# Laying out the intermediate tables of a three-layer graph network pair by pair, two rows to a partition

## The edit

Row order inside a pair changes in all four tables: partition p now holds the rows 2p and 2p+1 of the pair's block, so one partition's part of a plain transfer is one contiguous piece of 2 KB (p, q) or 1 KB (z, y) instead of two pieces of 1 KB or 512 B. The bytes are the same. Node n is therefore found in row (n & ~255) | ((n & 127) << 1) | ((n >> 7) & 1), and the gather indices of layers 1 and 2 are put through this once, in ten integer passes on VectorE before layer 0 starts (`rows_of_pairs`); the indices into x stay as they are. In layer 2 one transfer loads the y rows of two triples, 1 KB for each partition and tile, into one of two buffers, and waits for the triple that lies three back from the first of the two instead of four; its buffers move to memory of their own. The x loads and the output stores of layer 2 are not changed. The branch for unsorted input (`general`) follows suit and is not run here.

```diff
@@ -221,15 +223,16 @@
         hid_lo = [sb(f"hid_lo{i}", [P, 2, PAIR], FP32R) for i in range(2)]
         p_out = [t[:, :].rearrange("p (j f) -> p j f", j=2) for t in stored_rows]
         q_out = [part(2, H) for i in range(SLOTS)]
-        q_part = [part(2, H) for i in range(2)]
         z_out = [part(2, D) for i in range(SLOTS)]
         y_out = [part(2, D) for i in range(SLOTS)]
         distance = [part(2, P) for i in range(2)]
         triple_distance = [part(2 * SHARED, P) for i in range(2)]
         triple_select = [part(2 * SHARED, P) for i in range(2)]
-        triple_own, triple_out, triple_x, y_plus_sums = (
+        two_triples_own = [part(3, 2 * D) for i in range(2)]
+        triple_own = [two_triples_own[i // 2][:, :, (i % 2) * D:(i % 2 + 1) * D] for i in range(SLOTS)]
+        triple_out, triple_x, y_plus_sums = (
             [t.rearrange("p (j f) -> p j f", j=4)[:, 0:3, :] for t in flat]
-            for flat in ([t[:, :] for t in loaded_rows], [t[:, :] for t in stored_rows],
+            for flat in ([t[:, :] for t in stored_rows],
                          [t.rearrange("p a b -> p (a b)") for t in q_out],
                          [t.rearrange("p a b -> p (a b)") for t in agg]))
         triple_rows_in = [t.rearrange("p a b -> p (a b)")[:, 0:SHARED * D].rearrange("p (j f) -> p j f", j=SHARED)
...
@@ -362,6 +367,14 @@
         def pair_rows(table, s):
 
             return table[bass.ds(s.n * PAIR, PAIR), :].rearrange("(j p) f -> p j f", p=P)
+
+        def pair_major(table, s):
+
+            return table[bass.ds(s.n * PAIR, PAIR), :].rearrange("(p j) f -> p j f", j=2)
+
+        def pair_major_tile(table, k, j):
+
+            return table.rearrange("(k p j) f -> k j p f", p=P, j=2)[bass.ds(k, 1), j].rearrange("a p f -> (a p) f")
 
         def triple_rows(table, s):
 
...
@@ -461,8 +468,8 @@
                 if t.live():
                     sp.wait_ge(L0.rows_ready, t.n + 1)
                     sp.sem_inc(sp_may_load, 1)
-                    sp.dma_start(pair_rows(p_dram, t), p_out[t.slot][:, :, :]).then_inc(L0.stored[t.slot], 16)
-                    sp.dma_start(pair_rows(q_dram, t), q_out[t.slot][:, :, :]).then_inc(L0.stored[t.slot], 16)
+                    sp.dma_start(pair_major(p_dram, t), p_out[t.slot][:, :, :]).then_inc(L0.stored[t.slot], 16)
+                    sp.dma_start(pair_major(q_dram, t), q_out[t.slot][:, :, :]).then_inc(L0.stored[t.slot], 16)
 
             sp.wait_ge(flag_set, 1)
             general(0)
...
@@ -472,13 +479,17 @@
             general(1)
 
             def layer1_transfers(s):
-                load_own(L1, q_dram, H, s, L1.agg_ready)
+                if s.live():
+                    if s.has(SLOTS):
+                        sp.wait_ge(L1.agg_ready, s.back(SLOTS).n + 1)
+                        sp.sem_inc(sp_may_load, 1)
+                    sp.dma_start(own[s.slot], pair_major(q_dram, s)).then_inc(L1.own_loaded[s.slot], 16)
                 t = s.back(8)
                 if t.live():
                     sp.wait_ge(L1.rows_ready, t.n + 1)
                     sp.sem_inc(sp_may_load, 1)
-                    sp.dma_start(pair_rows(z_dram, t), z_out[t.slot][:, :, :]).then_inc(L1.stored[t.slot], 16)
-                    sp.dma_start(pair_rows(y_dram, t), y_out[t.slot][:, :, :]).then_inc(L1.stored[t.slot], 16)
+                    sp.dma_start(pair_major(z_dram, t), z_out[t.slot][:, :, :]).then_inc(L1.stored[t.slot], 16)
+                    sp.dma_start(pair_major(y_dram, t), y_out[t.slot][:, :, :]).then_inc(L1.stored[t.slot], 16)
             pipeline(sp, layer1_transfers, PAIRS, 8, rounds=3)
 
             all_stored(sp, L1.stored, 2 * SLOT_USES)
...
@@ -487,11 +498,18 @@
             def layer2_loads(s):
                 if s.live():
                     if s.has(SLOTS):
-                        sp.wait_ge(L2.y_added, s.back(SLOTS).n + 1)
                         sp.wait_ge(L2.x_added, s.back(SLOTS).n + 1)
                         sp.sem_inc(sp_may_load, 1)
-                    sp.dma_start(triple_own[s.slot], triple_rows(y_dram, s)).then_inc(L2.own_loaded[s.slot], 16)
                     sp.dma_start(triple_x[s.slot], triple_rows(x, s)).then_inc(L2.x_loaded[s.slot], 16)
+                    if s.slot % 2 == 0:
+                        if s.has(SLOTS):
+                            sp.wait_ge(L2.y_added, s.back(SLOTS - 1).n + 1)
+                            sp.sem_inc(sp_may_load, 1)
+                        two = s.use * (SLOTS // 2) + s.slot // 2
+                        y_pairs = y_dram.rearrange("(j r) f -> r j f", j=3)[bass.ds(two * PAIR, PAIR), :, :]
+                        sp.dma_start(two_triples_own[s.slot // 2].rearrange("p j (i f) -> p j i f", i=2),
+                                     y_pairs.rearrange("(p i) j f -> p j i f", i=2)
+                                     ).then_inc(L2.two_loaded[s.slot // 2], 16)
             sp.wait_ge(padding_stored, 16)
             pipeline(sp, layer2_loads, TRIPLES, 0)
             all_stored(sp, L2.stored, TRIPLE_USES)
...
@@ -784,6 +802,14 @@
             dve.wait_ge(const_made, 1)
             dve.tensor_scalar(ident[:, :], iota_row[:, :], iota_col[:, 0:1], None, op0=ALU.is_equal
                               ).then_inc(const_made, 1)
+            def rows_of_pairs(to, nodes, part_of, then):
+
+                dve.tensor_scalar(part_of, nodes, P - 1, 1, op0=ALU.bitwise_and, op1=ALU.logical_shift_left)
+                then(dve.tensor_scalar(to, nodes, 7, 1, op0=ALU.logical_shift_right, op1=ALU.bitwise_and))
+                then(dve.tensor_tensor(part_of, part_of, to, ALU.bitwise_or))
+                then(dve.tensor_scalar(to, nodes, 8, 8, op0=ALU.logical_shift_right, op1=ALU.logical_shift_left))
+                then(dve.tensor_tensor(to, to, part_of, ALU.bitwise_or))
+
             done = [0]
 
             def own_step(ins):
...
@@ -895,9 +921,11 @@
             dve.tensor_scalar(shared_i[:, :], shared_t[:, :], -1.0, None, op0=ALU.add)
             own_step(dve.tensor_scalar(shared_empty[:, :], shared_t[:, :], 0.0, -float(SENTINEL), op0=ALU.is_equal,
                                        op1=ALU.mult))
-            dve.tensor_scalar(triple_index[:, :].rearrange("p (s j) -> p j s", j=SHARED),
-                              merged_i[:, :].rearrange("p (j s) -> p j s", j=SHARED), 7, None,
-                              op0=ALU.logical_shift_right)
+            own_step(dve.tensor_scalar(merged_i[:, :], merged_i[:, :], 7, None, op0=ALU.logical_shift_right))
+            rows_of_pairs(triple_index[:, :].rearrange("p (s j) -> p j s", j=SHARED),
+                          merged_i[:, :].rearrange("p (j s) -> p j s", j=SHARED),
+                          index_part[:, 0:n_own].rearrange("p (j s) -> p j s", j=SHARED), own_step)
+            rows_of_pairs(pair_index[:, :], slot_index[:, :], index_part[:, :], own_step)
             own_step(dve.tensor_scalar(shared_i[:, :], shared_i[:, :], P - 1, None, op0=ALU.bitwise_and))
             blocks = triple_node[:, :].rearrange("p (s b) -> p b s", b=2 * SHARED)
             dve.tensor_copy(blocks[:, 0:SHARED, :], slot_node[:, 0:n_own].rearrange("p (j s) -> p j s", j=SHARED))
...
@@ -1002,7 +1033,7 @@
                     return
                 if s.has(SLOTS):
                     dve.wait_ge(L1.gathered[s.slot], s.use * 32)
-                dve.tensor_copy(gather_at[s.slot][:, 0:2], slot_index[:, bass.ds(s.n * 2, 2)]
+                dve.tensor_copy(gather_at[s.slot][:, 0:2], pair_index[:, bass.ds(s.n * 2, 2)]
                                 ).then_inc(L1.index_copied, 1)
 
             def nbr_lo_part(layer, s, tiles, width):
...
@@ -1175,7 +1206,7 @@
                         dve.wait_ge(L2.rows_ready, s.back(2).n + 1)
                     dve.tensor_tensor(x_plus_b2[s.half], b2_held.rearrange("p (a f) -> p a f", a=1)
                                       .to_broadcast([P, 3, D]), triple_x[s.slot], ALU.add).then_inc(L2.x_added, 1)
-                    dve.wait_ge(L2.own_loaded[s.slot], (s.use + 1) * 16)
+                    dve.wait_ge(L2.two_loaded[s.slot // 2], (s.use + 1) * 16)
                     dve.wait_ge(L2.summed, s.n + 1)
                     for j in range(3):
                         last = dve.scalar_tensor_tensor(y_plus_sums[s.half][:, j, :],
```

More of the change, by code:

```diff
@@ L184, in build @@
         shared_keys = sb("shared_keys", [TP, SHARED * SHARED_CHUNKS, P])
+        pair_index = sb("pair_index", [P, TILES], I32)
         triple_index = sb("triple_index", [P, TRIPLES * SHARED], I32)
@@ L189, in build @@
         shared_i, merged_i = (t.bitcast(I32) for t in spare[2:4])
+        index_part = layer_mem[:, 4096 + 4 * SHARED_FROM:4096 + 4 * SHARED_FROM + TILES].bitcast(I32)
         faults = sb("faults", [P, 8])
@@ L260, in build @@
         ge_put_at = sb("ge_put_at", [EP, 1], I32)
+        ge_part_at = sb("ge_part_at", [EP, 1], I32)
         ge_dst = sb("ge_dst", [EP, 1])
@@ L338, in __init__ @@
                     self.x_loaded = sems("x_in_loaded")
```

(21 more changed lines are left out.)

## The computation

```python
deg = segment_sum(ones, dst);  inv_deg = where(deg > 0, 1 / max(deg, 1), 0)
def sage(h, w_self, w_neigh, b):
    agg = segment_sum(h[src], dst) * inv_deg
    return h @ w_self + agg @ w_neigh + b
h = maximum(layernorm(x), 0)                    # x: [100000, 128]
h = relu(sage(h, ws0, wn0, b0))                 # 128 -> 256
h = relu(sage(h, ws1, wn1, b1))                 # 256 -> 256
out = x + sage(h, ws2, wn2, b2)                 # 256 -> 128
```

## Baseline

| | |
|---|---|
| time, median of 3 runs | 4406.74 us (4403.51 to 4408.93) |
| profiled execution, its own time | 4402.29 us |
| its span | 4399.9 us |
| granted TensorE clock, mean | 0.914 |
| busy: PE, DVE, ACT, POOL | 81%, 81%, 69%, 51% |
| HBM read, written | 451.43 MB, 360.72 MB |
| one VectorE pass of 128x512 (line 1140) | 0.69 us |

### Its profile

The page is one execution under the profiler, slowest core; times in us unless marked ns, Lnnn a source line. Parts: engine busy times, 40 slices in busy tenths (PEclk is TensorE's granted clock), DMA queues, the critical chain, the costliest instruction groups (busy, mean ns, idle before and its releaser), DMA issues. The chain is left out here.

```text
span 4399.9 us, 111303 instructions
## 1 busy us (share of the span) xinstructions
PE 3578.2 (81%) x22512; PEld 3214.9 (73%) x22512; DVE 3577.9 (81%) x12587; ACT 3017.4 (69%) x7987; POOL 2261.0 (51%) x2514
## 2 busy tenths in 40 slices
PE   0099999999999999999968888778777865666566
PEld 0089999999999999999967777777777755555555
DVE  7899999999999999999957676667676656666666
ACT  0088888888888888888756666666666656666666
POOL 0144444444444444444356555555555556666665
PEclk9999999999999999999999999999999976555655
DMA  1044444444444444444456667666666667777777
GB/s 48 13 130 141 142 144 142 141 144 144 141 143 144 141 141 144 143 140 143 137 167 191 193 190 200 187 197 194 191 193 193 194 197 217 220 219 218 219 218 207
DMA packets 1040429, 726.89 MB, mean 165 GB/s; under 512 B 102859, under 2 KB 1012307, under 8 KB 1040303
## 3 DMA queue, kind: packets, MB, share of 16 engines
q1 hardware_dynamic: 854418, 569.79, 42.9%
q0 software_dynamic: 80384, 104.91, 9.6%
q10 hardware_dynamic: 105600, 51.92, 4.0%
HBM read 451.43 MB, written 360.72 MB: 185 GB/s over the span
## 5 line engine op out<-in xcount | busy, mean ns | idle before, releaser
L576 POOL DMA_INDIRECT loaded_rows<-in_x,gather_at x784 | 861.5, 1099 | 1029.9 <-ACT h_nbr L670 889.0
L1247 PE MATMUL ps_out<-w_hi,hid_hi 128*128 128x512 f32 (+1 forms) x3136 | 1107.1, 353 | 260.3 <-issue 96.1
L590 POOL DMA_INDIRECT layer_mem<-p_rows,gather_at x784 | 786.5, 1003 | 583.5 <-issue 226.5
L1247 PE MATMUL ps_out<-w_lo,hid_hi 128*128 128x512 f32 (+1 forms) x3136 | 1061.9, 339 | 0.0
L1247 PE MATMUL ps_out<-w_hi,hid_lo 128*128 128x512 f32 (+1 forms) x3136 | 1056.4, 337 | 0.0
L1247 PEld LDWEIGHTS ps_out<-w_hi,hid_hi 128*128 128x128 f32 x3136 | 597.0, 190 | 406.8 <-issue 254.2
L603 POOL DMA_INDIRECT layer_mem<-z_rows,gather_at x528 | 525.6, 995 | 323.4 <-issue 152.7
L1247 PEld LDWEIGHTS ps_out<-w_hi,hid_lo 128*128 128x128 f32 x3136 | 597.5, 191 | 64.2
L1247 PEld LDWEIGHTS ps_out<-w_lo,hid_hi 128*128 128x128 f32 x3136 | 598.9, 191 | 50.2
L1140 DVE SCALAR_TENSOR_TENSOR hid_lo<-ps_out,hid_hi 128x512 fp32r<-128x512 f32 x392 | 270.3, 690 | 402.2 <-ACT hid_hi L748 342.2
L759 ACT ACTIVATE layer_mem<-iota_row,triple_node 128x128 f32<-128x128 f32 x1056 | 349.4, 391 | 259.4 <-issue 168.5
(11 more groups left out here) (159 smaller groups left out, 8970.6 us busy)
## 6 DMA issues: line engine op xcount, KB each, us to landing
p_rows<-stored_rows SPq DMA_DIRECT2D x392, 256.0 KB, 2.2
q_rows<-layer_mem SPq DMA_DIRECT2D x392, 256.0 KB, 2.7
loaded_rows<-q_rows SPq DMA_DIRECT2D x392, 256.0 KB
loaded_rows<-y_rows SPq DMA_DIRECT2D x264, 192.0 KB
layer_mem<-in_x SPq DMA_DIRECT2D x264, 192.0 KB
out_rows<-stored_rows ACTq DMA_DIRECT2D x264, 192.0 KB
loaded_rows<-in_x SPq DMA_DIRECT2D x392, 128.0 KB
z_rows<-layer_mem SPq DMA_DIRECT2D x392, 128.0 KB
```

Of the source, the lines that this page charges most:

```text
L576: pool.indirect_dma_start(raw[s.slot][:, 2 + j, :], None, table, bass.IndirectOffsetOnAxis(gather_at[s.slot][:, j:j + 1], axis=0), bounds_ ...
L590: pool.indirect_dma_start(rows_in[s.slot][:, j, 0:width], None, table, bass.IndirectOffsetOnAxis(gather_at[s.slot][:, j:j + 1], axis=0), b ...
L1247: ins = nc.tensor.matmul(o, a, b, start=n == 0, stop=n == len(terms) - 1)
```

## On the chip

The edit hardly moved the run time (+0.31%).

The changed kernel takes 4420.32 us (median of 11 runs, 4414.80 to 4423.38) against 4405.17 us for the kernel before beside it (4403.51 to 4408.93): a ratio of 1.0031, 95% interval 1.0021 to 1.0040. It is slower by 0.3%, where 96 us had been expected to go.

What follows compares the result with a forecast made beforehand. It took layer 0 as bound by VectorE, layer 1 as held by late transfers in a ring of waits, layer 2 as closest to DMA. 9 - 80 - 25 = -96 us gave 4310 us, range 4180 to 4420.

Steps and rivals of the forecast that it cites:

- 9 us lost in the start-up: Before layer 0: ten small VectorE index passes, priced at the 0.69 us of a 128x512 pass, add about 9 us.
- 80 us won in layer 1: Layer 1: half of ScalarE's 134.4 us y-store wait goes, scaled to 70 us, plus 10 us from the DMA engines.
- 25 us in layer 2: Layer 2: 192 of 1152 plain pieces per triple go, which might give 3% of 830 us, 25 us.
- Slower: Whole kernel: the outcome that the change makes it slower, given 0.12; its strongest way makes about 4442 us.
- layer 0 was bound by VectorE: Layer 0: VectorE sets the time, busy 1924.86 of 1960 us, with DMA engines busy 0.45 of the time.
- it could not lose: Layer 0: larger p and q store pieces can give nothing; the sum has no term for the layer beyond start-up.
- it is the transfers that are late: Layer 1: SyncE hardly waits for computed rows, 12.6 us, so the transfers are what comes late.
- a DMA share of 0.76 means a layer near its DMA bound: Layer 2: it is the layer closest to DMA, at a share of 0.76 and 219 GB/s.
- The y load's shorter lead: Layer 2, slower case: 384 KB y loads with only two buffers come late, adding 0.1 us to each of 264 triples.
- a packet costs nearly by its bytes: DMA packets: 34.8 ns at 647 B and 26.4 ns at 492 B, almost no fixed part, so engine time falls little.
- a gain in latency: Layer 1: shorter latency and earlier issue of transfers bring the gain, about half of the 134.4 us wait, scaled to 70 us.

## Review

### Why the prediction was wrong

The forecast was 4310 us, 9 us lost in the start-up, 80 us won in layer 1 and 25 us in layer 2. Measured were 4420 us against 4405: 6 us lost in the start-up, 18 us lost in layer 0, 7 us won in layer 1, nothing in layer 2. In the traces, 96 us to be won became 18 us lost: of these 114 us layer 1 has 73, layer 2 has 26, layer 0 has 18, and the start-up gave 3 back. Slower had been given 0.12.

**The main cause of the slowdown is not in the transfers: the change's new index table moved the tiles behind it.** (That nothing made up for it is the matter of layers 1 and 2 below.) It takes 3168 bytes a partition ahead of the tiles that hold the matmul operands of layer 0. With two unused tiles of that size in the old kernel, and nothing else changed, layer 0 took 2031.3 us, the changed kernel's 2030.4, and the time rose by 0.38% (0.26 to 0.51). With the table behind all other tiles, layer 0 of the changed kernel took 2015.6 us, against 2012.5 before, and the time was 1.0003 of before (0.9993 to 1.0012). The 512-column products took 394 to 396 ns with the shift and 389 to 392 ns without it. In the steady part a pair of tiles took 5.067 us without the shift and 5.107 us with it, whatever the pieces of the stores; 392 pairs at 0.040 us are 16 of the 18 us. The stores' larger pieces have at most a small part: with them put back alone layer 0 took 2028.7 us. Which of the moved tiles counts, and why, is not shown.

**That layer 0 was bound by VectorE was the first false step, and that it could not lose was held without a word on where the new table would lie.** In the steady part of the layer VectorE was busy 1780.7 us of 1800 and TensorE 1800.00 of 1800. The window first read began 70 us ahead of the layer's first gather, and so showed TensorE at 1878.68 of 1960 us, less than VectorE's 1924.86. A layer that TensorE paces has no slack for steps between products that are longer by 4 to 11 ns, as the last six of each pair were: a pair took 40 ns more.

**The start-up was right in kind and 2.6 us too dear.** Ten passes were priced, by their length, from the 0.69 us of a float pass of 512 elements over two inputs; the one-input integer passes of 528 elements took 0.43 us and of 792 elements 0.57 us, the two-input ones 0.71 and 0.98 us. It came to 6.4 us in place of 9.

```profile
194.43 0.43 DVE L808 TENSOR_SCALAR triple_index<-layer_mem 128x528 int32<-128x528 int32 x1
194.89 0.71 DVE L809 TENSOR_TENSOR layer_mem<-layer_mem,triple_index 128x528 int32<-128x528 int32 x1
...
197.34 0.57 DVE L808 TENSOR_SCALAR pair_index<-slot_index 128x792 int32<-128x792 int32 x1
197.94 0.98 DVE L809 TENSOR_TENSOR layer_mem<-layer_mem,pair_index 128x792 int32<-128x792 int32 x1
```

**In layer 1 the step that failed is "it is the transfers that are late", taken for the cause of the pace.** It was read from SyncE's short wait for computed rows, 12.6 us, and from it came the largest term of the forecast, 80 us: half of ScalarE's wait for the y store would go, and the layer would be shorter by that, 70 us, and by 10 us more. The wait did halve, 134.4 to 68.5 us, and 7 us of the layer's 1348 went. Halving the bytes of the own rows, leaving these loads out, or leaving out both stores brought layer 1 to 1356.8, 1353.3 and 1349.3 us, where the changed kernel with its table at the end took 1369.4 on the chip of the first of them; on the chips of the other two the kernel before was as slow or slower (4441.65 and 4447.40 us against 4441.05). None of it changed the pace by more than some 20 us, not even with SyncE idle for 659.6 of 1100 us. Leaving out one of a pair's two gathers brought it to 1008.9 us, with TensorE busy 798.86 of 800 us. So the wait for the store was a symptom: when it shrank, the other waits between the engines grew. All plain transfers at once were never left out.

**In layer 2 the step that failed is that a DMA share of 0.76 means a layer near its DMA bound, so that fewer pieces would give 25 us.** With half, or none, of the y rows' bytes it stayed at 851 us, and with one gather a step it took 586.6 us at a share of 1.00 and 292 GB/s. The forecast did not look at TensorE's granted clock there, 0.59 before and 0.56 after, and no run separates what it costs. The y load's shorter lead, held to be the risk, cost nothing that shows (839.4 to 840.0 us).

**What the gathers do** is shown in part. With two gathers a step GpSimd comes to make four or so in a row, and towards the end of such a row, in the pairs looked at, the engines that wait for TensorE's results get word of them 1 to 3 us after the modelled end; with one gather a step ScalarE starts 37 ns behind it (median). In layer 0, with two gathers in 5.07 us, no such rows form. That the gathers are the cause is shown by leaving one out; by what path they hold up the signals is not, nor is it shown whether the lateness accounts for all of the 332 us.

That a packet costs nearly by its bytes, which the prediction had right, would have been reason enough to expect little: it was set aside for a gain in latency, and no row showed that the layer's time hung on that latency. The start-up's direction is all that came out as reasoned.

### What to carry to other kernels

A new tile is a change to every tile behind it: where TensorE has no slack, allocate additions behind the operands, or time a kernel that has the tile and does not use it before anything is said of the change itself. Ask for the busy time of each engine in a window that leaves out the edges of a stage; where the two busiest are at 100% and 99%, look at which one's steps from start to start add up to the stage's period. And before a stage is sped up by lighter transfers, leave some of them out altogether: if the stage does not shorten, neither their pieces nor their bytes are what it is paced by, however long the wait for a store looks.

### What the runs showed of the hardware

- Moving the tiles in SBUF changed the steps between float32 matmuls of 512 columns here: layer 0's pair took 5.067 us with no shift, 5.080 us with 32 bytes, 5.097 us with 3200 and 5.107 us with 3168 bytes (means over the steady part of the layer). The figures for 0 and for 3168 bytes came out the same on each chip that they were run on. Which tile and which bits of the address matter was not tried.
- While GpSimd makes gathers in a row, many instructions of SyncE's queue, register moves among them, start 0.69 to 0.73 us apart: 760 such steps between 2300 and 3450 us in the kernel before, 740 of them while such a row ran, and none between 300 and 2100 us. With one gather a step there were 13 between 2300 and 3100 us.
- 16 DMA engines moved 292 GB/s of 512 B and 1 KB pieces at a share of 1.00; the 219 and 218 GB/s of layer 2 before and after were not their limit.
